# Turning gathered rows by transposing transfers instead of on TensorE

**Trace summary.** The page is one execution under the profiler, slowest core; times in us unless marked ns, Lnnn a source line. Parts: engine busy times, 40 slices in busy tenths (PEclk is TensorE's granted clock), DMA queues, the critical chain, the costliest instruction groups (busy, mean ns, idle before and its releaser), DMA issues.

```text
span 938.1 us, 24434 instructions
## 1 busy us (share of the span) xinstructions
PE 881.9 (94%) x8296; PEld 782.0 (83%) x8297; DVE 726.2 (77%) x1573; ACT 610.8 (65%) x839; POOL 296.4 (32%) x225
## 2 busy tenths in 40 slices
PE   0889999999999999999999976999999999999996
PEld 0678888878888888888888865889898998898875
DVE  7999999999999999999998835755555555555553
ACT  4899999988999999999983431333344333343332
POOL 1000002205013050040505644454555544554432
PEclk9999999999999999999999997999999999999998
DMA  9835656796886878867644994232233322232322
GB/s 342 296 129 176 230 190 239 184 364 177 272 298 163 296 181 270 285 178 275 201 141 133 267 244 79 31 63 45 45 50 46 54 50 45 45 46 41 51 36 24
DMA packets 62266, 147.29 MB, mean 157 GB/s; under 512 B 13792, under 2 KB 39776, under 8 KB 52352
## 3 DMA queue, kind: packets, MB, share of 16 engines
q1 hardware_dynamic: 46448, 127.53, 43.4%
q0 software_dynamic: 15760, 19.02, 12.4%
HBM read 115.33 MB, written 31.19 MB: 156 GB/s over the span
## 4 chain that ended last, share of the span: by engine, by line
PE 71%; DVE 14%; DMA 7%; ACT 3%; issue 3%; SPq 1%; POOL 1%; POOLq 0%; DVEq 0%; ACTq 0%
PE PS L1336 8%; PE PS L1329 8%; PE PS L1317 8%; PE PS L1349 7%; PE PS L1473 7%; PE PS L1512 6%; PE PS L1514 6%; PE PS L1513 6%; PE PS L1475 6%; PE PS L1474 6%; DVE W L874 4%; DVE W L905 2%; DVE W L899 2%; DMA table<-entry,slots 2%; PE PS L1490 2%
## 5 line engine op out<-in xcount | busy, mean ns | idle before, releaser
L764 ACT ACTIVATE R<-PS,b 128x256 f32<-128x256 f32 (+1 forms) x320 | 126.4, 446 | 255.0 <-PE PS L1475 253.4
L571 POOL DMA_INDIRECT out<-stage,dest x71 | 123.6, 1741 | 168.8 <-DVE stage L1177 102.3
L536 POOL DMA_INDIRECT table<-entry,slots x64 | 92.1, 1439 | 255.2 <-DVE slots L1003 238.2
L1512 PE MATMUL PS<-W,R 128*128 x568 | 156.0, 275 | 15.6 <-DVE stage L1177 13.0
L1473 PE MATMUL PS<-R,W 128*128 128x256 f16 (+1 forms) x608 | 156.8, 261 | 0.1
L1475 PE MATMUL PS<-R,W 128*128 128x256 f16 (+1 forms) x608 | 156.8, 261 | 0.0
L1474 PE MATMUL PS<-R,W 128*128 128x256 f16 (+1 forms) x608 | 156.0, 260 | 0.0
L1513 PE MATMUL PS<-W,R 128*128 x568 | 155.8, 274 | 0.0
L1514 PE MATMUL PS<-W,R 128*128 x568 | 155.7, 274 | 0.0
L874 DVE SCALAR_TENSOR_TENSOR W<-W 128x2048 f16<-128x2048 f32 x64 | 145.7, 2282 | 3.5 <-ACT W L643 3.5
L1329 PE MATMUL PS<-R,W 128*128 128x257 f16 x1024 | 123.1, 277 | 3.0 <-ACT R L617 3.0
(11 more groups left out here) (207 smaller groups left out, 1252.2 us busy)
## 6 DMA issues: line engine op xcount, KB each, us to landing
W<-adj_u SPq DMA_DIRECT2D x64, 1024.0 KB, 8.0
stage<-w_all SPq DMA_DIRECT2D x32, 512.0 KB, 5.4
W<-w_split SPq DMA_DIRECT2D x12, 1024.0 KB, 15.2
w_split<-stage_h SPq DMA_DIRECT2D x24, 256.0 KB, 3.2
w_split<-stage_l SPq DMA_DIRECT2D x24, 256.0 KB, 3.5
W<-x SPq DMA_DIRECT2D x4, 1024.0 KB, 9.9
x1t<-x SPq DMA_DIRECT2D x16, 256.0 KB, 3.0
xn_rows<-xnt_hl SPq DMA_DIRECT2D x16, 256.0 KB, 8.0
```

Of the source, the lines that this page charges most:

```text
L764: ins = act.activation(h32[:, f * n:(f + 1) * n], h1[q][:, (f % 2) * n:(f % 2 + 1) * n], ACT.Relu, scale=H_UP / (W_UP * CUR_UP), bias=b1[: ...
L1512: pe.matmul(o, hh[b][:, fs], w2h, start=(f == 0), stop=False)
```

**Old kernel.**

| | before |
|---|---|
| median of 3 runs | 942.39 us (942.29 to 943.42) |
| profiled execution, its own time | 940.29 us |
| its span, granted TensorE clock | 938.1 us, 0.988 |
| TensorE busy | 881.9 us (94%) |
| VectorE, ScalarE, GpSimd busy | 726.2, 610.8, 296.4 us |
| chain that ended last | TensorE 71%, VectorE 14%, DMA 7% |

**Computes.**

```python
x = x + gnn(layernorm(x), adj)            # 4096 x 4096 adjacency and its mask
# mixture of experts: 8 experts, the best 2 for each row, 256 -> 1024 -> 256
x_flat = layernorm(x)
weights, experts = top_k(softmax(x_flat @ router_w.T), 2)    # weights made to sum to 1
h = relu(einsum('lc,efc->lef', x_flat, w1) + b1)
y = einsum('lef,ecf->lec', h, w2) + b2
x = x + sum(y[l, experts[l]] * weights[l])
```

**Change tried.** From tile 8 on (`TURNED`) SyncE issues one transposing transfer for each 128 rows, from `xg` straight to `xs`, when the gather has landed and `hidden` of the tile two before is done. `x_turn` and `x_parts` remain for tiles 0 to 7. The next gather into the same `xg` waits for the turn's transfers, and `hidden` does too. SyncE loads the lists of rows six tiles ahead of its turns instead of all in a row.

```diff
+TURNED = 8
+        xs_in = [sem(f"xs_in{b}") for b in range(2)]
...
+        def rows_in(m, b):
+            j = 2 * m + b
+            if isinstance(j, int):
+                return 16 * sum(rows_of(i) // P for i in range(TURNED + b, j + 1, 2))
+            return 16 * SUB * (m - TURNED // 2 + 1)
...
+            def turn_rows(m, b):
+                j, k = 2 * m + b, row_buffer(m, b)
+                n = rows_of(j)
+                waits_apart(sp, (xg_in[k], gathered(j) if isinstance(j, int) else 16 * SUB * (m - 1)),
+                            (h1_ready, 4 * (j - 1)))
+                turned_rows = xs[b][:, 0:2 * DC * n].rearrange("p (k r) -> p k r", k=2 * DC)
+                for s in range(n // P):
+                    sp.dma_start_transpose(out=turned_rows[:, :, s * P:(s + 1) * P], in_=xg[k][:, s, :]
+                                           ).then_inc(xs_in[b], 16)
...
-            with sp.Fori(EARLY // 2, PAIR_LAST) as m:
-                load_list(m, 0)
-                load_list(m, 1)
-            load_list(PAIR_LAST, 0)
-            sp.wait_ge(tiles_ready, 6)
-            for j in range(PAIRS, TILES):
-                load_single_list(j)
+            for j in range(EARLY, TURNED + EARLY):
+                load_list(j // 2, j % 2)
+            with sp.Fori(TURNED // 2, PAIR_LAST - EARLY // 2) as m:
+                for b in range(2):
+                    load_list(m + EARLY // 2, b)
+                    turn_rows(m, b)
+            for j in range(2 * PAIR_LAST - EARLY, TILES):
...
+                turn_rows(j // 2, j % 2)
...                                          # gather, GpSimd
+                elif isinstance(j, int) and j < TURNED + 2:
+                    waits_apart(pool, (tok_ready, j + 1), (xt_ready, j - 3))
                 else:
-                    waits_apart(pool, (tok_ready, j + 1), (xt_ready, j - 1))
+                    waits_apart(pool, (tok_ready, j + 1), (xs_in[b], rows_in(m - 1, b)))
...                                          # ScalarE
-            with act.Fori(2, PAIR_LAST - 1) as m:
+            with act.Fori(TURNED // 2, PAIR_LAST) as m:
+                hidden(m, 0)
                 hidden(m, 1)
-                x_parts(m + 1, 0)
-                hidden(m + 1, 0)
-                x_parts(m + 1, 1)
...                                          # hidden, TensorE
-                wait(pe, xs_ready, j + 1)
+                if isinstance(j, int) and j < TURNED:
+                    wait(pe, xs_ready, j + 1)
+                else:
+                    wait(pe, xs_in[b], rows_in(m, b))
...                                          # step, TensorE
-                if more:
-                    x_turn(*((m, 1) if b == 0 else (m + 1, 0)))
+                following = 2 * m + b + 1
+                if isinstance(following, int) and following < TURNED:
+                    x_turn(following // 2, following % 2)
...
             hidden(PAIR_LAST, 0)
-            x_turn(PAIR_LAST, 1)
...
-                if following:
-                    x_turn(following // 2, following % 2)
```

More of the change, by code:

```diff
@@ L489, in _ @@
             sp.wait_ge(table_put, 16 * (8 * NQ + 1))
-            with sp.Fori(EARLY // 2, PAIR_LAST) as m:
-                load_list(m, 0)
-                load_list(m, 1)
-            load_list(PAIR_LAST, 0)
-            sp.wait_ge(tiles_ready, 6)
-            for j in range(PAIRS, TILES):
-                load_single_list(j)
+            for j in range(EARLY, TURNED + EARLY):
[5 more added lines that the diff above has]
+            for j in range(2 * PAIR_LAST - EARLY, TILES):
+                if j + EARLY < PAIRS:
+                    load_list((j + EARLY) // 2, (j + EARLY) % 2)
+                elif j + EARLY < TILES:
+                    sp.wait_ge(tiles_ready, 6)
+                    load_single_list(j + EARLY)
+                turn_rows(j // 2, j % 2)
             sp.wait_ge(y_put, puts_before(TILES))
@@ L594, in _ @@
             put(1, 1)
-            with pool.Fori(4, PAIR_LAST) as m:
+            step(TURNED // 2)
+            with pool.Fori(TURNED // 2 + 1, PAIR_LAST) as m:
                 step(m)
@@ L798, in _ @@
             act.wait_ge(tiles_ready, 4)
-            with act.Fori(2, PAIR_LAST - 1) as m:
+            hidden(2, 1)
+            x_parts(3, 0)
+            hidden(3, 0)
+            x_parts(3, 1)
+            hidden(3, 1)
+            with act.Fori(TURNED // 2, PAIR_LAST) as m:
+                hidden(m, 0)
                 hidden(m, 1)
-                x_parts(m + 1, 0)
-                hidden(m + 1, 0)
-                x_parts(m + 1, 1)
             act.wait_ge(tiles_ready, 6)
-            for j in range(2 * PAIR_LAST - 1, TILES):
+            for j in range(2 * PAIR_LAST, TILES):
                 hidden(j // 2, j % 2)
-                if j + 1 < TILES:
-                    x_parts((j + 1) // 2, (j + 1) % 2)
         @block.vector
@@ L1516, in second, with step @@
                 return following
-            def step(m, b, more=True):
+            def step(m, b):
                 hidden(m, b)
-                if more:
-                    x_turn(*((m, 1) if b == 0 else (m + 1, 0)))
+                following = 2 * m + b + 1
+                if isinstance(following, int) and following < TURNED:
+                    x_turn(following // 2, following % 2)
                 if not (isinstance(m, int) and 2 * m + b == 0):
@@ L1547, in _ @@
             for b in range(2):
-                pe.wait_ge(w_in[b], W_LOADED * E // 2)
+                pe.wait_ge(w_in[b], W_LOADED * (E // 2 + b))
             hidden(PAIR_LAST, 0)
-            x_turn(PAIR_LAST, 1)
             expert = {PAIRS: second(PAIR_LAST - 1, 1, next_single=PAIRS)}
```

**Outcome.** Run time went down by 1.3%.

The changed kernel took 930.7 us (median of four runs, 928.77 to 932.69) where the kernel before took 942.9 us in the same series: a ratio of 0.987, interval 0.984 to 0.990. The profiled execution took 929.15 us, with a span of 927.0 us.

A forecast was written before the change was run, and what follows sets the result against it. The prediction took TensorE to set the pace from tile 8 on. Removing its transposes, 10.4 us in pair tiles plus about 3 us in singles, would save some 13 us, giving 930 us, range 926.5 to 943.

The forecast's parts named there:

- ScalarE's copy is worth nothing: Pair tiles: ScalarE loses a copy of 1.02 us for each tile but has slack, so no gain was counted.
- a sum of 13 us: Transposes taken off TensorE in 23 pair tiles and 9 single tiles: together some 13 us gained.
- The pair tiles' term: Eight transposes taken off TensorE in each of 23 pair tiles: 23 x 0.45 us, 10.4 us gained.
- The singles' term: Four transposes taken off TensorE in each of 9 single tiles: about 0.3 us each, about 3 us gained.
- all on the path: Pair and single tiles from tile 8 on: the whole 13 us of transposes lies on the chain of waits.
- the transfers hide: Two added transposing transfers of 128 KB for each pair tile: estimated to hide, with nothing new waiting.
- twice a gather's 2.8 us: Pair tiles: two turns at up to twice a gather's landing time would fit, one after the other.
- the time in hand: Pair tiles: from xs coming free to the tile's own hidden(), about 1.5 periods or 15.7 us for the turn.
- The strongest way to the other side: Pair-tile loop: transfers four times slower than the gather or more; at 12 us a tile, near 967 us; slower overall 0.24.

**Why the prediction was right, and where a step was not.**

The main cause: TensorE sets the period of the pair tiles, and the change takes 0.45 us of transposes out of each. The period fell from 10.93 to 10.48 us, and the stretch with the 23 pair tiles by 10.48 us. With the eight transposes put back on TensorE, beside the transfers, the period was 10.93 us again and the stretch 262.31 us, where the kernel before had 262.29. With one transpose left of eight and the copy and its waits kept, the period was 10.53 us, as 10.93 less 7/8 of 0.45 has it. So the gain is TensorE's own time, and ScalarE's copy is worth nothing in the pair tiles, as the prediction said.

The prediction was 930 us from a sum of 13 us: 10.4 for the pair tiles and 3 for the singles. From the last turn on TensorE that both kernels make to the end, 11.63 us came. The pair tiles' term held. The singles' term is the one that was mis-sized: eight of the nine lie in a stretch that fell by 1.15 us, where 0.3 us each would make 2.4. The step that failed is "all on the path": the durations of a single tile's four transposes on the chain (0.22 to 0.38 us) were taken for time that would come back, but in the single tiles TensorE doesn't run without a gap. The chain of the kernel before has idle pieces there, with no wait that the profile shows, such as this one right behind the first of these turns:

```profile
864.62 0.50 issue
```

In tile 33 `second` starts 0.22 to 0.23 us behind what stands ahead of it on TensorE: the first of four transposes before, a single transpose where only one was left, the last matmul of `hidden` after the change. The transposes fill this time and don't add to it. What came back is the 0.13 us between `hidden` and the turn. With four transposes put back that wait for nothing, it was 0.06 us; so the waits ahead of the turn are at least a part of it. The stretch agrees: 82.0 us before, 81.5 with three of four transposes gone and the copy and its waits kept, 80.8 after the change, 80.7 with the transposes put back beside it. These are single traces, and the rest of the 1.15 us, in tiles 31 and 32 and in pauses inside `second` that differ from tile to tile, wasn't followed up. What holds `second` for 0.23 us was not tested, nor why the 48 matmuls of `hidden` take 3.9 us in most single tiles, before and after, though the first few of them follow each other at 0.056 us, which would make 2.7.

That the median came within 1 us of the forecast is in part luck: the time ahead of tile 8, which the change doesn't touch, moved by up to 4.8 us between profiled executions, and in the later series the gain was 9.4 us instead of 12.2.

That the transfers hide was right, but not by the bounds given. The prediction let each take twice a gather's 2.8 us; two of them would be 11.2 us, which is over the period of 10.5 us that it names for throughput. As the time in hand it named 15.7 us, from the end of `hidden` two tiles back. In the trace the turn of tile 20 starts 5.7 us after that point, since the gather stands behind an older tile's scattering adds in GpSimd's order; 10.0 us remain, of which issue and transfer use 3.3. In throughput, two transfers need 2.5 us of SyncE's issue for each 10.48 us.

The strongest way to the other side was a transfer four times slower than the gather, which for two is 22 us, and a loop that runs at the transfers' pace; it was priced at 12 us a tile, ending near 967 us. With each transfer issued four times a tile took 12.0 us of SyncE's queue, and the kernel 978.6 us. A loop at the transfers' pace is real, then, only the change is far from it. The loop was not all of that price: in that run the first turned tile was also late, with 20.3 us between two starts of `second` where the period is 10.5 and the granted clock at half for 6.8 us of it, and the single tiles were slower too, 73.7 against 67.7 us from `second` of tile 29 to that of tile 38.

The Trainium skill, in "VectorE: DVE Perf Modes" (The three transpose paths), gives a 128x128 transpose of bfloat16 390 ns on TensorE and 1309 ns through the DMA crossbar; its rules for kernel authors advise TensorE where a destination in PSUM will do, and the crossbar otherwise. Here the rows are needed in SBUF, where ScalarE had to copy them from PSUM, so the advice points the way that the change went. The traces bear out the order of the two: eight transposes hold TensorE for 0.45 us in the pair tiles, a transfer of four such blocks takes SyncE 1.22 us to issue and the DMA engines 0.8 us to move. The slower path won, since it is the one off the engine that sets the period.

**What to carry to other kernels.**

Here work taken from the engine that is busy without a gap came back one for one, although the replacement takes longer elsewhere; show such a thing by the period of the loop, since the run's total moves with stages that the change doesn't touch. Before you count a row of the chain as gain, ask whether the engine runs at its own pace there: the transposes of a pair tile gave back their whole 0.45 us, while in most single tiles their 0.23 us lay in a pause that stayed. For a transfer moved to another queue, add up all that this queue issues in one period, lists and waits included, and look up in the trace when its input really lands, not when its buffer comes free.

**What the runs showed of the hardware.**

A transposing transfer of 128 rows of 512 float16 took a median of 1.22 us to issue on SyncE's queue in the kernel after, and 1.26 to 1.27 us with four times as many. A list load of 2 KB took 0.36 us there. In the DMA view of one pair tile its two transfers, issued together, moved as two bursts in packets under 512 bytes, at 193 to 236 GB/s where the DMA engines were busy for 90% or more. The Trainium skill, in "Advanced Engine Details and Errata" (X-Bar Transpose), expects 350 to 400 GB/s; by that view this case's transfers, 128 KB each, did not reach it, and no larger ones were run.

With a DMA share of 0.45 instead of 0.30, the matmuls, the adds and the gathers kept their pace: TensorE 80.00 of 80 us busy, a pair's two adds at 1.62 and 2.10 us and a gather's issue at 1.02 us as before. The turn that waits for the gather began 2.84 us after its issue started, and before the change a gather landed in 2.8 us. With four times as many transfers, at a DMA share of 0.74 in the pair tiles (675 to 890 us), a gather's landing took a median of 3.7 us.

The granted clock was halved for 6.8 us while TensorE waited some 8 us for the first turned tile in that run, and the 48 matmuls of `hidden` that fell partly into it took 6.9 us instead of 5.2.
